# Queries from raw transposed tokens, the norm's factor applied in the softmax

## The diff under test

The queries are projected from transposed raw tokens instead of normalized ones. The mean over the input features is taken out of the query weights by a matmul with a matrix of 1/256 and a subtraction in place; since the weights are then free of a mean, the tokens' mean drops out, and the norm's factor of each token is applied, with 1/16, as a per-row scale in the exponentials. The norm, its transposes, and all keys are placed behind the first slice of scores or later. The query weights get a load of their own on ScalarE's queue, the key and value weights are loaded after the first two transposed context blocks, the token block is padded to 128 partitions, and the warm-up has 9 matmuls instead of 22.

```diff
-WARM = 22
-IDENT_STEPS, CONSTS = 2, 11
+WARM = 9
+IDENT_STEPS, CONSTS = 3, 12
...
-        xnT_banks = [ptb, [scores[:, 2 * BANK:3 * BANK], tail]]
+        xT_banks = [ptb, [scores[:, 2 * BANK:3 * BANK], tail]]
+        wq_mean = mb[:, 0:D]
+        row_scale = tail[:, 0:PAIRS]
...
+        xT = rows[3][:, 0:KD * TOK].rearrange("p (k t) -> p k t", k=KD)
...
         @block.sync
-            sp.dma_start(x0[0:PT, :, :], x).then_inc(x_in, 16)
-            sp.dma_start(wp[:, 0:3, :, :], wproj[:, 0:3]).then_inc(wp_in, 16)
+            sp.dma_start(x0[:, :, :], x).then_inc(x_in, 16)
...
                 for b in (0, 1):
                     load_columns(b, part)
+            sp.dma_start(wp[:, 1:3, :, :], wproj[:, 1:3]).then_inc(wp_in, 16)
...
         @block.gpsimd
+            made(pool.memset(average[:, :], 1.0 / D))
...
         @block.scalar
+            act.dma_start(wp[:, 0, :, :], wproj[:, 0]).then_inc(wq_in, 16)
             for h in range(2):
                 c = slice(h * HT, (h + 1) * HT)
-                act.wait_ge(xnT_ps, 2 * h + 1)
-                act.copy(xnT[:, 0, c], xnT_banks[h][0][:, c]).then_inc(xnT_act, 1)
-            q_to_sbuf(0)
-            q_to_sbuf(1)
+                for k in range(KD):
+                    act.wait_ge(xT_ps, 2 * h + k + 1)
+                    act.copy(xT[:, k, c], xT_banks[h][k][:, c]).then_inc(xT_act, 1)
+            for h in range(2):
+                c = slice(h * HT, (h + 1) * HT)
+                for m in range(KD):
+                    act.wait_ge(q_ps, 2 * h + m + 1)
+                    act.copy(qT[:, m, c], q_banks[h][m][:, c]).then_inc(q_act, 1)
+            act.wait_ge(xnT_ps, 1)
+            act.copy(xnT[:, 0, :], ptb[0][:, 0:TOK]).then_inc(xnT_act, 1)
+            act.wait_ge(sq_ps, 1)
+            act.activation(sq[:, :], row_scale, ACT.Copy, scale=SCALE).then_inc(sq_ready, 1)
...
                     act.activation(probs[:, j * SC:(j + 1) * SC], score_bank(j), ACT.Exp, bias=nm[:, n:n + 1],
-                                   accum_out=rs[:, 4 * n + j:4 * n + j + 1]).then_inc(exp_done, 1)
+                                   scale=sq[:, n:n + 1], accum_out=rs[:, 4 * n + j:4 * n + j + 1]).then_inc(exp_done, 1)
...
         @block.vector
             dve.wait_ge(x_in, 16)
-            layernorm(x0, 0, PAIRS, xn_ready)
-            for h in range(2):
-                c = slice(h * HT, (h + 1) * HT)
-                dve.wait_ge(xnT_ps, 2 * h + 2)
-                dve.tensor_copy(xnT[:, 1, c], xnT_banks[h][1][:, c]).then_inc(xnT_dve, 1)
-            q_to_sbuf(0)
-            q_to_sbuf(1)
+            for n in (0, 1):
+                token_stats(x0, n)
+            dve.wait_ge(wq_in, 16)
+            dve.wait_ge(wq_mean_ps, 1)
+            mean = wq_mean.rearrange("p (a d) -> p a d", a=1).broadcast_to([P, KD, D])
+            dve.tensor_tensor(wp[:, 0, :, :], wp[:, 0, :, :], mean, ALU.subtract).then_inc(wq_ready, 1)
+            for n in (2, 3):
+                ins = token_stats(x0, n)
+            link(ins)
+            aggregate(0, PAIRS)
+            normalize(x0, 0, PAIRS, xn_ready)
+            dve.wait_ge(xnT_ps, 2)
+            dve.tensor_copy(xnT[:, 1, :], ptb[1][:, 0:TOK]).then_inc(xnT_dve, 1)
...
-                dve.tensor_reduce(nm[:, n:n + 1], mx[:, 4 * n:4 * n + 4], AXX, ALU.max,
-                                  negate=True).then_inc(negmax_ready, 1)
+                link(dve.tensor_reduce(mraw[:, n:n + 1], mx[:, 4 * n:4 * n + 4], AXX, ALU.max, negate=True))
+                if n == 0:
+                    dve.wait_ge(sq_ready, 1)
+                dve.tensor_tensor(nm[:, n:n + 1], mraw[:, n:n + 1], sq[:, n:n + 1], ALU.mult).then_inc(negmax_ready, 1)
...
         @block.tensor
+            def tokens_transposed(h):
+                for k in range(KD):
+                    for n in (2 * h, 2 * h + 1):
+                        transpose(xT_banks[h][k][:, n * PT:(n + 1) * PT], x0[0:PT, n, k * P:(k + 1) * P], xT_ps if n % 2 else None)
+            def query_weight_mean():
+                for k in range(KD):
+                    ins = mm(wq_mean, average[:, :], wp[:, 0, k, :], start=k == 0, stop=k == KD - 1)
+                ins.then_inc(wq_mean_ps, 1)
             def project_queries(h):
-                pe.wait_ge(xnT_act, h + 1)
-                pe.wait_ge(xnT_dve, h + 1)
+                pe.wait_ge(xT_act, 2 * h + 2)
...
+            def normalized_transposed():
+                pe.wait_ge(q_act, 4)
+                pe.wait_ge(xn_ready, PAIRS)
+                for k in range(KD):
+                    for n in range(PAIRS):
+                        transpose(ptb[k][:, n * PT:(n + 1) * PT], xn[0:PT, n, k * P:(k + 1) * P], xnT_ps if n == PAIRS - 1 else None)
+            def query_row_scale():
+                for h in range(2):
+                    ins = mm(row_scale[h * HALF:(h + 1) * HALF, :], ident[0:PT, h * SQ:h * SQ + HALF], nr[0:PT, 3, :],
+                             start=True, stop=True, tile_position=(0, h * HALF), skip_group_check=True)
+                ins.then_inc(sq_ps, 1)
...
-            for h in range(2):
-                pe.wait_ge(xn_ready, 2 * h + 2)
-                for k in range(KD):
-                    for n in (2 * h, 2 * h + 1):
-                        transpose(xnT_banks[h][k][:, n * PT:(n + 1) * PT], xn[0:PT, n, k * P:(k + 1) * P], xnT_ps if n % 2 else None)
-            pe.wait_ge(wp_in, 16)
+            pe.wait_ge(x_in, 16)
+            tokens_transposed(0)
+            pe.wait_ge(wq_in, 16)
+            query_weight_mean()
+            tokens_transposed(1)
+            pe.wait_ge(wq_ready, 1)
             project_queries(0)
             project_queries(1)
-
-            project_keys(0)
...
                     ins.then_inc(score_ps, 1)
+                    if n == 0 and j == 0:
+                        normalized_transposed()
+                        query_row_scale()
                 if n == 0:
+                    project_keys(0)
                     project_keys(1)
                     project_values(0)
```

More of the change, by code:

```diff
@@ L138, in build @@
         mask = sb("mask", [P, PT])
+        average = sb("average", [P, P])
+        xT = rows[3][:, 0:KD * TOK].rearrange("p (k t) -> p k t", k=KD)
+        sq = sb("sq", [P, PAIRS])
+        mraw = sb("mraw", [P, PAIRS])
         below = sb("below", [P, E, E])
@@ L170, in build @@
         idle = sb("idle", [P, 1])
-        x_in, wp_in, wo_in, rw_in = sem("x_in"), sem("wp_in"), sem("wo_in"), sem("rw_in")
+        x_in, wq_in, wp_in, wo_in, rw_in = sem("x_in"), sem("wq_in"), sem("wp_in"), sem("wo_in"), sem("rw_in")
         rws_ready = sem("rws_ready")
@@ L179, in build @@
         dve_step = sem("dve_step")
+        xT_ps, xT_act, wq_mean_ps, wq_ready = sem("xT_ps"), sem("xT_act"), sem("wq_mean_ps"), sem("wq_ready")
+        sq_ps, sq_ready = sem("sq_ps"), sem("sq_ready")
         xn_ready, xnT_ps, xnT_act, xnT_dve = sem("xn_ready"), sem("xnT_ps"), sem("xnT_act"), sem("xnT_dve")
-        q_ps, q_act, q_dve = sem("q_ps"), sem("q_act"), sem("q_dve")
+        q_ps, q_act = sem("q_ps"), sem("q_act")
         k_ps, k_act, k_dve = sem("k_ps"), sem("k_act"), sem("k_dve")
@@ L402, in split_hi @@
                 act.copy(whi[u // IC % 2][:, chunk_cols(u)], packed(u)).then_inc(whi_done, 1)
-            def q_to_sbuf(h):
-                act.wait_ge(q_ps, 2 * h + 1)
-                c = slice(h * HT, (h + 1) * HT)
-                act.activation(qT[:, 0, c], q_banks[h][0][:, c], ACT.Copy, scale=SCALE).then_inc(q_act, 1)
+            act.dma_start(wp[:, 0, :, :], wproj[:, 0]).then_inc(wq_in, 16)
             for h in range(2):
                 c = slice(h * HT, (h + 1) * HT)
-                act.wait_ge(xnT_ps, 2 * h + 1)
-                act.copy(xnT[:, 0, c], xnT_banks[h][0][:, c]).then_inc(xnT_act, 1)
-            q_to_sbuf(0)
-            q_to_sbuf(1)
+                for k in range(KD):
[10 more added lines that the diff above has]
+            act.activation(sq[:, :], row_scale, ACT.Copy, scale=SCALE).then_inc(sq_ready, 1)
             act.wait_ge(k_ps, 1)
@@ L445, in _ @@
                     act.activation(probs[:, j * SC:(j + 1) * SC], score_bank(j), ACT.Exp, bias=nm[:, n:n + 1],
-                                   accum_out=rs[:, 4 * n + j:4 * n + j + 1]).then_inc(exp_done, 1)
+                                   scale=sq[:, n:n + 1], accum_out=rs[:, 4 * n + j:4 * n + j + 1]).then_inc(exp_done, 1)
                 act.activation(probs[:, KV:KV + PT], tails[:, :], ACT.Exp, bias=nm[:, n:n + 1],
-                               accum_out=rs[:, 4 * n + 3:4 * n + 4]).then_inc(exp_done, 1)
+                               scale=sq[:, n:n + 1], accum_out=rs[:, 4 * n + 3:4 * n + 4]).then_inc(exp_done, 1)
                 if n in (1, 2):
@@ L829, in project_queries @@
                     for k in range(KD):
-                        ins = mm(q_banks[h][m][:, c], wp[:, 0, k, m * P:(m + 1) * P], xnT[:, k, c], start=k == 0,
```

(16 more changed lines are left out.)

## What the kernel has to compute

```python
def _layernorm(x, axis=-1, eps=1e-05):
    m = jnp.mean(x, axis=axis, keepdims=True)
    v = jnp.var(x, axis=axis, keepdims=True)
    return (x - m) / jnp.sqrt(v + eps)

# attention; x is the normalized input, k_cache = v_cache = ctx_2048 (8, 1500, 256)
q = x @ wq.T;  k_new = x @ wk.T;  v_new = x @ wv.T
k = concatenate([k_cache, k_new], axis=1)
v = concatenate([v_cache, v_new], axis=1)
attn = softmax(q @ k.T / 16)
out = (attn @ v) @ wo.T

x = x + attention(_layernorm(x), ctx_2048, ctx_2048, wq, wk, wv, wo)
x = x + experts(_layernorm(x))     # sum over e of (silu(x @ gate_e.T) * (x @ up_e.T)) @ down_e.T * w_e
```

## The kernel as it stood

| | |
|---|---|
| median of 3 runs | 208.85 us (208.74 to 210.82) |
| profiled execution | 208.73 us |
| its span in the trace | 207.2 us |
| TensorE busy | 200.3 us (97%) |
| VectorE busy | 132.1 us (64%) |
| ScalarE busy | 85.8 us (41%) |
| GpSimd busy | 4.8 us (2%) |
| HBM read | 38.97 MB |

### Its profile

How to read it: one execution, slowest core, us unless ns; L and a number is a source line. 1 busy time by engine, 2 the same in 40 slices (tenths; PEclk the granted TensorE clock), 3 DMA queues, 4 the chain that set the end, 5 groups by cost and what they waited for, 6 DMA issues and landing times.

```text
span 207.2 us, 3334 instructions
## 1 busy us (share of the span) xinstructions
PE 200.3 (97%) x1209; PEld 163.9 (79%) x1209; DVE 132.1 (64%) x300; ACT 85.8 (41%) x179; POOL 4.8 (2%) x15
## 2 busy tenths in 40 slices
PE   7999999999999999999999999999999999999982
PEld 7973645736646768999899999999999999999971
DVE  0932343536846756877548787878778787877543
ACT  2020251614505364683444554545363636352320
POOL 7200000000000000000000000000000000000000
PEclk9999999999999999999999999999999999999998
DMA  6999999999999998000889495493799600000002
GB/s 194 408 419 411 414 406 417 412 406 406 419 410 410 411 414 361 11 2 0 28 182 175 53 286 23 145 192 11 272 75 28 23 0 3 2 0 0 3 0 89
DMA packets 9983, 41.01 MB, mean 198 GB/s; under 512 B 1216, under 2 KB 2432, under 8 KB 9968
## 3 DMA queue, kind: packets, MB, share of 16 engines
q1 hardware_dynamic: 9728, 40.58, 64.0%
q10 hardware_dynamic: 240, 0.23, 0.4%
HBM read 38.97 MB, written 0.46 MB: 190 GB/s over the span
## 4 chain that ended last, share of the span: by engine, by line
PE 96%; DVE 1%; issue 0%; POOL 0%; DVEq 0%; POOLq 0%
PE scores L881 30%; PE ptb L917 19%; PE ob L955 10%; PE scores L985 10%; PE ob L881 8%; PE tail L821 4%; PE ptb L813 2%; PE mb L944 2%; PE ptb L845 2%; PE scores L813 1%; PE tail L1004 1%; PE ob L966 1%; PE mb L837 1%; PE ptb L830 1%; PE ob L837 1%; PE tail L869 1%
## 5 line engine op out<-in xcount | busy, mean ns | idle before, releaser
L474 ACT CAST hhi<-rows 128x448 fp32r<-128x448 f32 (+1 forms) x33 | 18.2, 555 | 51.3 <-DVE rows L743 44.9
L749 DVE TENSOR_TENSOR hlo<-rows,hhi 128x448 fp32r<-128x448 f32 (+1 forms) x33 | 20.1, 611 | 21.1 <-ACT hhi L474 21.1
L881 PE MATMUL scores<-x2hi,whi 128*128 128x448 f32 (+1 forms) x116 | 30.6, 344 | 0.1
L881 PE MATMUL scores<-x2hi,wlo 128*128 128x448 f32 (+1 forms) x116 | 29.8, 338 | 0.0
L881 PE MATMUL scores<-x2lo,whi 128*128 128x448 f32 (+1 forms) x116 | 29.8, 338 | 0.0
L649 DVE TENSOR_TENSOR wlo<-ring,whi 128x768 fp32r<-128x768 f32 x28 | 26.7, 958 | 2.6
L917 PE MATMUL ptb<-hhi,whi 128*128 128x448 f32 (+1 forms) x74 | 25.3, 341 | 0.0
L917 PE MATMUL ptb<-hhi,wlo 128*128 128x448 f32 (+1 forms) x74 | 25.0, 338 | 0.0
L917 PE MATMUL ptb<-hlo,whi 128*128 128x448 f32 (+1 forms) x74 | 24.9, 337 | 0.0
L402 ACT CAST whi<-ring 128x768 fp32r<-128x768 f32 x28 | 23.2, 831 | 0.0
L881 PEld LDWEIGHTS scores<-x2hi,whi 128*128 128x128 f32 x116 | 20.3, 188 | 2.1 <-issue 0.9
(11 more groups left out here) (169 smaller groups left out, 253.6 us busy)
## 6 DMA issues: line engine op xcount, KB each, us to landing
rows<-ctx_n SPq DMA_DIRECT2D x24, 512.0 KB, 12.8
ring<-wffn SPq DMA_DIRECT2D x14, 768.0 KB, 13.2
ring<-ctx_t SPq DMA_DIRECT2D x8, 1000.0 KB, 9.5
ring<-ctx_t SPq DMA_DIRECT2D x8, 500.0 KB, 7.4
first<-wffn SPq DMA_DIRECT2D x2, 768.0 KB, 18.9
rows<-w32T SPq DMA_DIRECT2D x6, 224.0 KB, 11.5
wp<-wproj SPq DMA_DIRECT2D x1, 768.0 KB, 5.7
x<-xp SPq DMA_DIRECT2D x1, 448.0 KB, 4.1
```

Source lines behind the costliest of these rows:

```text
L474: act.copy(hhi[b % 2][:, t], hid[b % 2][:, t]).then_inc(hhi_done, 1)
L749: dve.tensor_tensor(hlo[b % 2][:, t], hid[b % 2][:, t], hhi[b % 2][:, t].bitcast(F32), ALU.subtract).then_inc(hlo_done, 1)
L881: ins = mm(dst, w[k], xx[:, k, t], start=n == 0, stop=n == 3 * KD - 1)
```

## On the chip

The edit cost 0.81% of the run time.

The changed kernel takes 210.54 us (median of 4, 210.51 to 210.57) against 208.81 us before: a ratio of 1.0081 with a 95% interval of 1.0061 to 1.0101. It is 1.73 us slower; the profiled execution took 210.52 us with a span of 208.9 us.

A forecast was written before the change was run, and what follows sets the result against it. TensorE, busy 97% of the span, was taken to bound the kernel. About 3.9 us gained less about 3.4 us added left 0.5 us, mostly lost waiting for loads: 208.6 us, between 207.3 and 210.3.

The forecast's parts named there:

- TensorE's useful work starts at about 5.5 us: Before the first scores: the shortened warm-up, which filled the time to 9.38 us, lets useful TensorE work start 3.9 us earlier.
- the end of the first values comes 0.5 us earlier: Net at the end of the first values: 3.9 us gained less about 3.4 us added, so only about 0.5 us.
- the 3.4 us of the sum: Added before the first scores: transposes 1.3 us, query-weight mean 0.9, subtraction with hand-overs about 1.0 (partly hidden), row factor 0.2.
- the second set of transposes: Sixteen more TensorE transposes on the path to the first scores, claimed to add 1.3 us.
- The half microsecond: At the second pair's scores: the net gain of about 0.5 us meets full DMA engines; context lands at about 30.4 us.
- The bytes ahead don't shrink: Loads ahead of the second pair's context stay as many, so TensorE, come earlier, waits there and goes on nearly as before.
- The added VectorE step: In the softmax, before each exponential: claimed to hide behind the weighted sums of later pairs.
- The rival: Late query weights or slow early matmuls cost about 3 us before the first scores: 211.5 us; slower by over 1%: 0.12.

## Looking back

### Why the prediction was wrong

The forecast was no change, 208.6 us between 207.3 and 210.3; measured were 210.54 us, 0.8% slower.

The main cause of the outcome is the load stream. Taking the query weights out of the joint load of 6 KB per row made the first loads slower, so that the context of the second pair came about 1.2 us later and TensorE, though early, waited for it 0.87 and 0.55 us. With the first loads of before put back the changed kernel took 209.27 us, 1.27 less, and the second slice of the second pair's scores started at 30.34 instead of 31.53; with these loads back and only the joint load split into query weights and the rest, in the same order on one queue, it took 210.83, and that slice started at 31.17. So the split alone gives 0.83 of the 1.19 us; the other changes to the first loads give the rest together. The second cause is the softmax chain: with the per-row scale and the multiplication behind the maximum taken out of it (which leaves the norm's factor out of the scores), the changed kernel took 209.88 us, 0.66 less. With both put back it took 208.71, the time of before (208.68 on the same chip).

Step by step:

- *TensorE's useful work starts at about 5.5 us, and the end of the first values comes 0.5 us earlier.* The net was right: the tail scores, which come right behind them, start at 23.42 instead of 23.96, 0.54 us earlier. The start was not: the tokens landed at 6.18 instead of 4.90, and the first transposes began at 6.20, 3.21 us ahead of before and not 3.9. The added work was smaller than the 3.4 us of the sum: from the first transposes to the tail scores it is 17.22 us against 14.55, 2.67 more, mainly as the second set of transposes took 0.92 us and not 1.3, and half of the raw ones ran during the subtraction. The two errors cancelled; that the net came out right is luck.
- *The half microsecond is lost to the load stream, as TensorE waits for the second pair's context.* This mechanism was right, and it is the reason that a kernel with both causes removed is as fast as before: TensorE arrived at 28.21 us in the changed kernel (28.49 before) and at 27.64 in the one with both causes removed, and waited in both.
- *The bytes ahead don't shrink, so TensorE goes on nearly as before, from about 30.4 us.* This is the step that failed. It took the stream as fixed by its bytes and looked only at what the change adds to them (64 KB, whose removal alone gave 210.49 us against 210.54). The change also cut a load into pieces of 2 and 4 KB per row: from 3 to 5.5 us it moved 0.61 MB instead of 0.86, and the second slice started at 31.53 instead of 30.37. With a stream already met by TensorE at 30.32, the 1.16 us of delay were lost in full.
- *The added VectorE step hides behind the weighted sums of later pairs.* This failed too. For the second pair the maximum, the exponentials, the split of two pieces of expert weights on ScalarE and VectorE and the scaling of the sums are one chain, which ended just ahead of TensorE before. In the timeline of the kernel before the scaling of the sums (`on`) ends at 41.18, and TensorE takes its result at 41.38:

  ```profile
  40.70 0.48 DVE L669 TENSOR_SCALAR on<-ob,rinv 128x256 f32<-128x256 f32 x1
  ```

  ```profile
  41.38 0.37 PE L813 MATMUL mb<-ident,on 120*128 120x120 f32 x2
  ```

  The change makes it longer by the multiplication (0.19 us from one start to the next) and by about 0.09 us in each of four exponentials (762 instead of 673 ns for the large ones, 475 instead of 388 for the small one), a term that the sum lacked. That is an estimated 0.54 us against 0.20 us of slack, so some 0.34 us. Now TensorE waits for it until 42.96, and 0.47 us are lost there and 0.1 at the next pair.
- *The rival: late query weights or a slow pace of the first matmuls, 211.5 us.* The side was right, the way not. The query projections ran at the old pace (1.51 us for the second half, before and after); the first four transposes took 0.89 us instead of 0.60. The granted clock was 1.00 (the 2.4 GHz level) in both, and why the transposes were slower stays open. Nor were the query weights late: the matmuls of their mean follow the transposes without a gap. And the first scores started 3.2 us earlier, where the rival had them about 3 us later than forecast.

One part stays open. By 28 us the kernel with the split load had moved 0.17 MB less than the one with the joint load, which is an estimated 0.4 us at 412 GB/s, while the second slice came 0.83 us later. A slice can start only when its last piece has landed, and the views show the mean of the 16 engines; which of them was last wasn't seen. With the query weights on the first queue behind the padded tokens the kernel took 211.6 us at nearly the bytes of the changed kernel (10.15 against 10.19 MB by 28 us). There the trace gives the reason: TensorE idled 1.25 us for the context, the granted clock fell to 0.50 for about 3.4 us, and the third pair's scores started 0.87 us later.

### What to carry to other kernels

Where a resource is already met without slack (here a stream that TensorE waited 0.05 us for), a change on another engine gained nothing by coming earlier here, and what slowed the resource was paid in full: look at how loads are cut and not only at their bytes. A small step on an engine that is far from full is not hidden by that: follow its own chain to the next point where the busy engine takes the result, and read the slack there. And an operand that moves into an instruction can lengthen it; take its duration from a row with the same operands.

### What the runs showed of the hardware

Splitting one load of 768 KB (6 KB of each row of 8 KB) into 2 KB and 4 KB pieces lowered the rate from 377 to 293 GB/s from 3 to 5.5 us, with the DMA engines full in both; the kernel took 1.56 us longer, of which 0.83 show as a later second slice. The DMA view from 4.5 to 5 us shows it at the level of packets, first in the kernel with the query weights alone behind the tokens (2 KB pieces), then in the kernel before (6 KB pieces):

```profile
q1 hardware_dynamic: 28, 0.06, 82.0%
```

```profile
q1 hardware_dynamic: 32, 0.20, 97.7%
```

Worked out as the share of 16 engines' time over the packets, a packet took an estimated 0.23 us with 2 KB and 0.24 us with 6 KB; in the kernel with the split load, from 4 to 4.5 us, a 2 KB packet took 0.16 us (39 packets, 76.6%). So here a busy DMA engine moved far less in small pieces. The Trainium skill ("DMA: Bandwidth & Descriptors", "Specifications") names 512 B as the smallest transfer for line rate. Here pieces four times as large were still slower, and the measurement decides.

A second queue didn't bring the tokens in earlier: with the query weights on ScalarE's queue the tokens landed at 6.18 us, on the first queue behind the tokens at 4.26. The Trainium skill ("DMA: Bandwidth & Descriptors", "Issuing engines are not separate DMA queues") says that loads of all issuing engines run on the same 16 DMA engines and interleave. The trace agrees, with 107 packets of the one and 111 of the other from 3 to 5.5 us.

TensorE's granted clock fell during an idle: with the query weights on the first queue TensorE stood 1.25 us for the context, the clock fell to 0.50 (the 1.2 GHz level) for about 3.4 us, and the 24 score matmuls took 6.79 us instead of the 5.18 us that the same group takes at 1.00.
